# Layer norms of a four-layer network: two of four chunks scaled on VectorE, two on ScalarE

## The chip, the core and the metric

One core of a Trainium2 chip runs the whole program in one launch. The metric is the device time in microseconds. The kernel before took 1282.05 us (median of three runs, 1280.99 to 1282.49).

The core has five engines with a program each, and they meet at semaphores only. TensorE (PE in the profile, PEld its weight loads) multiplies matrices, VectorE (DVE) and ScalarE (ACT) work elementwise, GpSimd (POOL) does small or spare elementwise work, and SyncE (SP) issues the DMAs. An engine runs its own program strictly in order: an instruction that waits holds up all that stand behind it on that engine.

## What is computed

The input is `x`, 2 x 1024 tokens of 128 features, float32. Eight layers follow each other, and behind each stands the same norm without parameters:

```python
def _layernorm(x, axis=-1, eps=1e-05):
    m = jnp.mean(x, axis=axis, keepdims=True)
    v = jnp.var(x, axis=axis, keepdims=True)
    return (x - m) / jnp.sqrt(v + eps)

x = _layernorm(x + _L0_attn_ref(x, ...))   # rotary attention              -> norm ln0
x = _layernorm(x + _L0_ffn_ref(x, ...))    # 8 experts, experts choose     -> ln1
x = _layernorm(x + _L1_attn_ref(x, ...))   # attention on sinks and window -> ln2
x = _layernorm(x + _L1_ffn_ref(x, ...))    # 6-bit quantised linear layer  -> ln3
x = _layernorm(x + _L2_attn_ref(x, ...))   # tree attention                -> ln4
x = _layernorm(x + _L2_ffn_ref(x, ...))    # linear layer, weights +1/-1   -> ln5
x = _layernorm(x + _L3_attn_ref(x, ...))   # graph attention, inside it a  -> ln6
                                           # norm with gamma and beta (n3)
x = _layernorm(x + _L3_ffn_ref(x, ...))    # 16 experts, tokens choose two -> ln7
```

So there are nine norms: ln0 to ln7, and n3 inside the graph attention.

## The kernel before

The tokens lie in SBUF as 16 tiles of 128 tokens by 128 features, and every norm works through them in four chunks of four tiles (`NCH = 4`, c = 0 to 3). Each layer and each norm is a `Stage` with one function per engine, and `program` strings the stages together: an engine runs its part of stage one, then of stage two, and so on. Nothing else orders the work. What an engine does in a norm therefore stands, in its program, between its part of the layer before and its part of the layer behind.

One norm (`layer_norm`, line 132) runs so:

- VectorE takes the statistics of all four chunks, one chunk after the other: four `bn_stats` (line 157), four `bn_aggr` (160), and variance plus epsilon (162).
- GpSimd makes the scale for each chunk: the power -0.5 (line 172, `rstd`), the product of mean and scale (174), and its negative (176, `shift`). Only behind the third does it raise `rstdd`.
- ScalarE scales each chunk with four instructions, `x = src * rstd + shift` (line 191), and raises `normd`.
- TensorE transposes each chunk into PSUM (line 184) where the next layer wants the features on the partitions (ln0, ln1, ln3, ln4, ln5, ln6); chunk c waits for its scaled tokens and, from c = 2, for the copy of chunk c - 2, since there are two PSUM banks.
- ScalarE copies each transposed chunk to `xT` (line 197). Its program is: scale 0, scale 1, copy 0, scale 2, copy 1, scale 3, copy 2, copy 3.

The norms ln2, n3 and ln7 have no transposes. Behind ln2 the quantised layer takes its chunks on VectorE (13 linked instructions for each chunk, lines 1399 to 1411), while GpSimd adds a bias (1439). Behind n3, VectorE multiplies by gamma (2059) and adds (2061), chunk by chunk. Behind ln7, SyncE stores each chunk (2195).

Three other steps matter. In both expert stages (`moe`, called m0 and m3), ScalarE and VectorE split `xT` in two 16-bit parts (lines 878 and 884), TensorE computes the routing (678) and then the first layer of an expert (1024), and GpSimd splits the experts' weights (974, 977, 980) and starts the accumulator (994). In m0 VectorE searches the experts' thresholds (lines 755 to 775). Ahead of the attention behind ln1, VectorE also quantises that layer's weights (1399 to 1411 on one tile).

Of the kernel before, what the change touches and what calls it, by code (L numbers as in the profile page):

```python
# [9 lines left out]
ALU = mybir.AluOpType  # L10
# [9 lines left out]
NCH = 4  # L20
# [49 lines left out]
def constants(nc, sb, sem, c_ident, c_cos, c_sin, c_tri):  # L70

    k = Stage()
    k.ident = sb("ident", [128, 128], FP32)
    k.ident16 = sb("ident16", [128, 128], BF16)
    k.identh = sb("identh", [128, 128], FP16)
    k.cos = sb.big("cos", [128, T], FP32)
    k.sin = sb.big("sin", [128, T], FP32)
    k.tri = sb("tri", [128, 3, 128], FP32)
    k.negmask = sb("negmask", [128, 128], BF16)
    k.ones16 = sb("ones16", [128, 128], BF16)  # L80
    k.lower16 = sb("lower16", [128, 128], BF16)
    k.half = sb("half_exponent", [128, NT], FP32)
    k.stats = sb("ln_stats", [128, NT, 6], FP32)
    k.mv = sb("ln_mean_var", [128, NT, 2], FP32)
    k.vareps = sb("ln_var_eps", [128, NT], FP32)
    k.rstd = sb("ln_rstd", [128, NT], FP32)
    k.shift = sb("ln_shift", [128, NT], FP32)
    k.norms = k.norms_tr = 0
    k.links = Links(sem("dve_chain"))
    shared = {}  # L90

    def share(name, count):

        if name not in shared:
            shared[name] = [sem(name), 0]
        shared[name][1] += count
        return shared[name][0], shared[name][1] - count
    k.share = share


    k.ln_sems = [sem("ln_" + w) for w in ("var_done", "pool_chain", "rstd_done", "x_done", "transposed", "xT_done")]
    k.loaded, k.tables = sem("consts_loaded"), sem("tables_loaded")


    k.params = sem("params_loaded")
    k.params_loads = 0
    k.made = sem("consts_made")
    k.MADE = 6

    def sync(sp):  # L110
        sp.dma_start(k.ident[:, :], c_ident).then_inc(k.loaded, 16)
        sp.dma_start(k.tri[:, :, :], c_tri).then_inc(k.loaded, 16)

    def load_tables(sp):
        sp.dma_start(k.cos[:, :], c_cos).then_inc(k.tables, 16)
        sp.dma_start(k.sin[:, :], c_sin).then_inc(k.tables, 16)

    def gpsimd(pool):
        nc.gpsimd.memset(k.ones16[:, :], 1.0).then_inc(k.made, 1)
        nc.gpsimd.memset(k.half[:, :], -0.5).then_inc(k.made, 1)  # L120
        pool.wait_ge(k.loaded, 32)
        nc.gpsimd.tensor_scalar(k.negmask[:, :], k.tri[:, 1, :], -1e30, None, ALU.mult).then_inc(k.made, 1)
        nc.gpsimd.tensor_copy(k.lower16[:, :], k.tri[:, 1, :]).then_inc(k.made, 1)
        nc.gpsimd.tensor_copy(k.ident16[:, :], k.ident[:, :]).then_inc(k.made, 1)
        nc.gpsimd.tensor_copy(k.identh[:, :], k.ident[:, :]).then_inc(k.made, 1)

    k.sync, k.gpsimd, k.load_tables = sync, gpsimd, load_tables
    return k
# [2 lines left out]

def layer_norm(nc, sb, sem, k, name, src, src_ready, x, xT, psum):

    s = Stage()
    stats, mv, vareps, rstd, shift = k.stats, k.mv, k.vareps, k.rstd, k.shift
    n = k.norms
    nt = k.norms_tr
    k.norms += NCH  # L140
    vard, pool_chain, rstdd, normd, trd, xTd = k.ln_sems
    if xT is not None:
        k.norms_tr += NCH

    def x_ready(eng, c):
        eng.wait_ge(normd, n + c + 1)

    def xT_ready(eng, c):
        eng.wait_ge(xTd, nt + c + 1)

    s.x_ready, s.xT_ready = x_ready, xT_ready

    def vector(dve):
        def stat(c):
            src_ready(dve, c)
            for t in range(4 * c, 4 * c + 4):
                last = nc.vector.bn_stats(stats[:, t, :], src[:, t, :])  # L157
            k.links(dve, last)
            for t in range(4 * c, 4 * c + 4):
                last = nc.vector.bn_aggr(mv[:, t, :], stats[:, t, :])  # L160
            k.links(dve, last)
            nc.vector.tensor_scalar(vareps[:, 4 * c:4 * c + 4], mv[:, 4 * c:4 * c + 4, 1], LN_EPS, None,  # L162
                                    ALU.add).then_inc(vard, 1)

        for c in range(NCH):
            stat(c)

    def gpsimd(pool):
        for c in range(NCH):
            pool.wait_ge(vard, n + c + 1)  # L170
            ts = slice(4 * c, 4 * c + 4)
            nc.gpsimd.tensor_tensor(rstd[:, ts], vareps[:, ts], k.half[:, 0:4], ALU.pow).then_inc(pool_chain, 1)  # L172
            pool.wait_ge(pool_chain, 2 * (n + c) + 1)
            nc.gpsimd.tensor_tensor(shift[:, ts], mv[:, ts, 0], rstd[:, ts], ALU.mult).then_inc(pool_chain, 1)
            pool.wait_ge(pool_chain, 2 * (n + c) + 2)
            nc.gpsimd.tensor_scalar(shift[:, ts], shift[:, ts], -1.0, None, ALU.mult).then_inc(rstdd, 1)  # L176

    def tensor(pe):
        for c in range(NCH):
            x_ready(pe, c)  # L180
            if c >= 2:
                xT_ready(pe, c - 2)
            for j in range(4):
                last = nc.tensor.transpose(psum[c % 2][:, 128 * j:128 * j + 128], x[:, 4 * c + j, :], k.ident[:, :])
            last.then_inc(trd, 1)

    def scalar(act):
        def apply(c):
            act.wait_ge(rstdd, n + c + 1)
            for t in range(4 * c, 4 * c + 4):  # L190
                last = nc.scalar.activation(x[:, t, :], src[:, t, :], ACT.Identity, scale=rstd[:, t:t + 1], bias=shift[:, t:t + 1])  # L191
            last.then_inc(normd, 1)

        def copy_transposed(c):
            if xT is not None:
                act.wait_ge(trd, nt + c + 1)
                nc.scalar.activation(xT[:, 512 * c:512 * c + 512], psum[c % 2][:, :], ACT.Copy).then_inc(xTd, 1)

        apply(0)
        for c in range(1, NCH):  # L200
            apply(c)
            copy_transposed(c - 1)
        copy_transposed(NCH - 1)

    s.vector, s.gpsimd, s.scalar = vector, gpsimd, scalar
    if xT is not None:
        s.tensor = tensor
    return s
# [1819 lines left out]
def inner_norm(nc, sb, sem, k, x, acc, gamma_d, beta_d, src_ready):  # L2028
# [7 lines left out]
    k.params_loads += 2  # L2036
    s.acc_done = sem("n3_acc_done")
    ln = layer_norm(nc, sb, sem, k, "n3", acc, src_ready, z, None, None)

    def sync(sp):  # L2040
# [30 lines left out]
def program(nc, a, out):  # L2071
    with ExitStack() as ctx:  # L2072
        sb = Buffers(ctx, nc, 144 * 1024)

        def sem(name):
            return ctx.enter_context(nc.semaphore(name))
# [5 lines left out]
        x = sb("x", [128, NT, 128], FP32)  # L2082
        xT = sb("xT", [128, N], FP32)
        acc = sb("acc", [128, NT, 128], FP32)
        k = constants(nc, sb, sem, a["c_ident"], a["c_cos"], a["c_sin"], a["c_tri"])


        inp = Stage()
        x_loaded = [sem("x%d_loaded" % c) for c in range(NCH)]
        in_tr = sem("in_tr")  # L2090
        xT_in = sem("xT_in")
        x16_up = sem("x16_upper")
        x16 = sb.big("x16", [128, 2, N], FP16)

# [20 lines left out]
        def vector(dve):  # L2115
            for c in range(NCH):
# [10 lines left out]
                                lambda eng, c: eng.wait_ge(x_loaded[c], 16), lambda eng: eng.wait_ge(xT_in, NCH), banks)  # L2127
        stages.append(att0)
        ln0 = layer_norm(nc, sb, sem, k, "ln0", acc,
                         lambda eng, c: eng.wait_ge(att0.acc_done, 120 if c < 2 else 128),  # L2130
                         x, xT, banks[0:2])
# [3 lines left out]
        def moe(name, E, F, prefix, ln, choice):  # L2135
# [6 lines left out]
            else:  # L2142
# [6 lines left out]

        ms = moe("m0", 8, 512, "L0_ffn_", ln0, True)  # L2150
        ln1 = layer_norm(nc, sb, sem, k, "ln1", acc, lambda eng, c: eng.wait_ge(ms[-1].acc_done, 4 * 8 - 3 + c),
                         x, xT, banks[0:2])
        stages += ms + [ln1]
# [106 lines left out]
```

## Time and profile before

| | |
|---|---|
| time, median of three runs | 1282.05 us |
| the profiled execution: span from the first to the last instruction | 1280.4 us |
| PE busy | 1002.9 us (78%) |
| DVE busy | 979.7 us (77%) |
| ACT busy | 778.8 us (61%) |
| POOL busy | 462.6 us (36%) |
| granted TensorE clock, mean | 0.860 of full speed |

The profiled execution is known by its span, 1280.4 us; the page gives no other time for it. The median of the runs is 1.65 us longer, which is what lies around the span.

Times in the rows count from the start of the span. A row of the timeline has the start, the time taken (from the first start to the last end where instructions were merged), engine, line, operation, the names and shapes, the count, and in brackets the idle time of that engine before it and what ended it.

No engine is busy throughout: the stages have different limits, so a share of the whole span does not say what a norm costs. That is read from the timeline of each norm.

### The profile page before, as it was taken

The page shows a single profiled execution, that of the slowest core. Times are in us where ns is not written, and L with a number is a line of the kernel's source. Part 1 is how long each engine was busy: PE and PEld are TensorE (multiplying, and loading weights), DVE is VectorE, ACT ScalarE, POOL GpSimd, SP SyncE. Part 2 cuts the span into 40 slices and gives each one's busy share as a digit, 9 for nine tenths or more (in the row PEclk, how much of TensorE's full clock was granted, in tenths as well). Part 3 has the DMA queues.
Part 4 walks back from the last instruction along what each step waited for, and adds up shares of the span by engine and source line. Part 5 has one row for each costly group of instructions (what it writes and reads, how often), then busy time and mean ns, then how long its engine had stood idle before and what let it go on. Part 6 is the DMA issues. An engine that isn't in the chain of part 4 may idle for free. (4 is left out here: it accounts for less than half of the span.)

```text
span 1280.4 us, 27624 instructions
## 1 busy us (share of the span) xinstructions
PE 1002.9 (78%) x9422; PEld 756.8 (59%) x9422; DVE 979.7 (77%) x2111; ACT 778.8 (61%) x1404; POOL 462.6 (36%) x466
## 2 busy tenths in 40 slices
PE   4999999999997698999852466656654336999995
PEld 2678788787785476677632364434443234676764
DVE  4777777777764878799767776999955776888887
ACT  3566665665665577799642248665625135788886
POOL 3444443443342722223023201544515145344442
PEclk9999999999998699999965578777766675999998
DMA  5000000000000101020000000000000000000001
GB/s 173 2 1 2 0 0 0 0 0 0 0 1 1 33 2 34 18 54 18 1 0 1 0 1 1 1 0 0 0 1 1 0 1 17 10 25 25 25 16 33
DMA packets 22097, 15.90 MB, mean 12 GB/s; under 512 B 2625, under 2 KB 20369, under 8 KB 22034
## 3 DMA queue, kind: packets, MB, share of 16 engines
q1 hardware_dynamic: 22034, 15.09, 4.0%
q8 instruction: 36, 0.59, 0.2%
q14 instruction: 27, 0.22, 0.1%
HBM read 14.03 MB, written 1.05 MB: 12 GB/s over the span
## 5 line engine op out<-in xcount | busy, mean ns | idle before, releaser
L1148 DVE TENSOR_TENSOR area<-area 128x512 f16<-128x512 f32 x256 | 183.9, 762 | 44.0 <-ACT area L1105 40.6
L1099 ACT ACTIVATE area<-psum,m_b1T 128x512 f32<-128x512 f32 x256 | 170.5, 686 | 44.3 <-DVE area L1148 24.0
L1041 PE MATMUL psum<-area 128*128 128x128 f16 x3072 | 196.5, 221 | 1.1 <-DVE acc L1162 1.1
L1041 PEld LDWEIGHTS psum<-area 128*128 128x128 f16 x3072 | 186.0, 99 | 17.8 <-issue 1.3
L1024 PE MATMUL psum<-area 128*128 128x512 f16 x768 | 190.9, 394 | 5.5 <-POOL area L980 5.5
L484 ACT ACTIVATE area<-psum,a_nmax 128x128 f32<-128x128 f32 (+2 forms) x192 | 105.0, 582 | 111.5 <-DVE a_nmax L555 97.1
L400 PE MATMUL psum<-area 128*128 128x129 f32 x1152 | 157.4, 282 | 3.2 <-DVE acc L566 1.8
L600 POOL TENSOR_TENSOR area<-area 128x512 f32<-128x512 f32 x64 | 81.2, 1269 | 213.6 <-DVE area L548 213.5
L555 DVE TENSOR_REDUCE a_nmax<-psum 128x1 f32<-128x128 f32 (+7 forms) x128 | 97.0, 758 | 70.0 <-PE psum L375 68.0
L1105 ACT ACTIVATE area<-area 128x512 f16<-128x512 f32 x256 | 149.6, 623 | 0.0
L400 PEld LDWEIGHTS psum<-area 128*128 128x128 f32 x1152 | 138.6, 192 | 13.3 <-issue 3.9
L974 POOL TENSOR_SCALAR m_w<-m_w 128x256 f32<-128x256 f32 (+1 forms) x48 | 65.6, 1366 | 216.6 <-PE psum L1041 121.1
L1024 PEld LDWEIGHTS psum<-area 128*128 128x128 f16 x768 | 72.8, 101 | 82.4 <-issue 17.8
L1669 POOL TENSOR_TENSOR area<-area 128x896 f16<-128x896 f32 x32 | 74.4, 2342 | 128.7 <-DVE area L1661 128.0
L372 PE MATMUL psum<-area 128*128 128x512 f16 (+3 forms) x576 | 115.9, 329 | 5.2 <-ACT area L456 3.6
L1703 ACT ACTIVATE area<-psum 128x1024 f32<-128x1024 f32 (+2 forms) x80 | 71.6, 942 | 52.2 <-PE psum L1606 50.5
L494 ACT ACTIVATE area<-psum 128x128 f32<-128x128 f32 (+2 forms) x192 | 87.1, 489 | 25.9 <-PE psum L386 25.9
L172 POOL TENSOR_TENSOR ln_rstd<-ln_var_eps,half_exponent 128x4 f32<-128x4 f32 x36 | 37.9, 1053 | 173.2 <-DVE ln_var_eps L162 173.0
L386 PE MATMUL psum<-ident,area 128*128 128x128 f32 x576 | 85.2, 275 | 1.8 <-ACT area L484 0.7
L1669 DVE TENSOR_TENSOR area<-area 128x1024 f16<-128x1024 f32 (+1 forms) x48 | 79.4, 1657 | 5.4 <-ACT area L1651 3.6
L1601 PE MATMUL psum<-area 128*128 (+2 forms) x192 | 63.7, 411 | 18.8 <-ACT area L1703 16.9
L372 PEld LDWEIGHTS psum<-area 128*128 128x128 f16 x576 | 55.2, 98 | 38.5 <-DVE area L548 3.7
(292 smaller groups left out, 1839.5 us busy)
## 6 DMA issues: line engine op xcount, KB each, us to landing
m_w<-L_ffn_W_in SPq DMA_DIRECT2D x16, 256.0 KB, 3.0
m_w<-L_ffn_W_in SPq DMA_DIRECT2D x32, 128.0 KB, 2.2
x<-L_attn_x_in SPq DMA_DIRECT2D x4, 256.0 KB, 5.0
out<-x SPq DMA_DIRECT2D x4, 256.0 KB, 2.3
area<-L_attn_w_aq_in SPq DMA_DIRECT2D x1, 512.0 KB, 6.1
area<-L_attn_w_ak_in SPq DMA_DIRECT2D x1, 512.0 KB, 6.8
area<-c_cos_in SPq DMA_DIRECT2D x1, 512.0 KB, 7.6
area<-c_sin_in SPq DMA_DIRECT2D x1, 512.0 KB, 8.2
```

The costliest lines, as they stand in the source:

```text
L372: last = nc.tensor.matmul(S[slot + half][:, 0:hi - lo], qT[:, qp, b, 128 * i:128 * i + 128], kT[:, kp, b, lo:hi], start=(qp + kp == 0), st ...
L386: last = nc.tensor.transpose(TR[no % 2][:, 128 * j:128 * j + 128], P[:, p % 2, 512 * g + 128 * j:512 * g + 128 * j + 128], k.ident[:, :])
L400: last = nc.tensor.matmul(o, PT[:, no % RING, j, :], vo[:, b, 4 * g + j, 0:129], start=(g == 0 and j == 0), stop=(4 * g + j == ORDER[p]))
L484: last = nc.scalar.activation(P[:, p % 2, 512 * hf:512 * hf + m], S[sl + hf][:, 0:m], ACT.Exp, bias=nmax[:, p % 2:p % 2 + 1])
L494: nc.scalar.activation(PT[:, no % RING, 0:m, :], TR[no % 2][:, 0:128 * m].rearrange("p (j q) -> p j q", j=m), ACT.Copy).then_inc(ptd, 1)
L555: nc.vector.reduce_max(nmax[:, p % 2:p % 2 + 1], pairs[p % 2][:, 0:128 * (ORDER[p] + 1)], AX.X, negate=True).then_inc(maxd, 1)
L1024: last = nc.tensor.matmul(U[n % 4], w1h[:, slot, wp, 128 * f:128 * f + 128], x16[:, xp, 512 * c:512 * c + 512], start=(wp + xp == 0), stop ...
L1041: last = nc.tensor.matmul(Y[l % 2][:, 128 * j:128 * j + 128], hT[:, l % 4, hp, f, 128 * j:128 * j + 128], w2h[:, slot, wp, 128 * f:128 * f ...
L1099: nc.scalar.activation(h32[:, n % 4, :], U[n % 4], ACT.Gelu, scale=1.0 / WS, bias=b1T[:, bass.ds(2 * FB * turn + FB * (l // 4) + f, 1)]).t ...
L1105: nc.scalar.activation(hT[:, l % 4, 0, f, :], h32[:, n % 4, :], ACT.Copy).then_inc(upper_done, 1)
L1148: nc.vector.tensor_tensor(hT[:, l % 4, 1, f, :], h32[:, n % 4, :], hT[:, l % 4, 0, f, :], ALU.subtract).then_inc(low_done, 1)
L1669: subtract(lo, P[:, e, 0:widths[e]], hi, ALU.subtract).then_inc(lower[me], 1)
```

## The change

In every norm ScalarE scales chunks 0 and 1 as before. VectorE scales chunks 2 and 3, as `(src - mean) * rstd`, with one `tensor_scalar` for each tile, behind all four statistics in its program. For these chunks GpSimd makes the power alone, and no shift. ScalarE's program becomes: scale 0, scale 1, copies 0 to 3. A reader of chunk 2 or 3 waits for two semaphores, that of ScalarE and that of VectorE. The two semaphores of the input's transposes become the norms' own, which changes no order.

```diff
     def x_ready(eng, c):
-        eng.wait_ge(normd, n + c + 1)
+        eng.wait_ge(act_done, na + min(c + 1, BY_ACT))
+        if c >= BY_ACT:
+            eng.wait_ge(dve_done, nd + c - BY_ACT + 1)
...
+        def apply(c):
+            dve.wait_ge(rstdd, n + c + 1)
+            for t in range(4 * c, 4 * c + 4):
+                last = nc.vector.tensor_scalar(x[:, t, :], src[:, t, :], mv[:, t, 0:1], rstd[:, t:t + 1],
+                                               ALU.subtract, ALU.mult)
+            last.then_inc(dve_done, 1)
+
         for c in range(NCH):
             stat(c)
+        for c in range(BY_ACT, NCH):
+            apply(c)
 
     def gpsimd(pool):
         for c in range(NCH):
             pool.wait_ge(vard, n + c + 1)
             ts = slice(4 * c, 4 * c + 4)
-            nc.gpsimd.tensor_tensor(rstd[:, ts], vareps[:, ts], k.half[:, 0:4], ALU.pow).then_inc(pool_chain, 1)
-            pool.wait_ge(pool_chain, 2 * (n + c) + 1)
-            nc.gpsimd.tensor_tensor(shift[:, ts], mv[:, ts, 0], rstd[:, ts], ALU.mult).then_inc(pool_chain, 1)
-            pool.wait_ge(pool_chain, 2 * (n + c) + 2)
+            power = nc.gpsimd.tensor_tensor(rstd[:, ts], vareps[:, ts], k.half[:, 0:4], ALU.pow)
+            if c >= BY_ACT:
+                power.then_inc(rstdd, 1)
+                continue
+            power.then_inc(shift_chain, 1)
+            pool.wait_ge(shift_chain, 2 * (na + c) + 1)
+            nc.gpsimd.tensor_tensor(shift[:, ts], mv[:, ts, 0], rstd[:, ts], ALU.mult).then_inc(shift_chain, 1)
+            pool.wait_ge(shift_chain, 2 * (na + c) + 2)
             nc.gpsimd.tensor_scalar(shift[:, ts], shift[:, ts], -1.0, None, ALU.mult).then_inc(rstdd, 1)
...
-        apply(0)
-        for c in range(1, NCH):
+        for c in range(BY_ACT):
             apply(c)
-            copy_transposed(c - 1)
-        copy_transposed(NCH - 1)
+        for c in range(NCH):
+            copy_transposed(c)
```

The first place is ScalarE at ln0, from the end of the first attention to the first expert stage; `x<-acc` is the scaling, `xT<-psum` the copy of a transposed chunk, `area<-xT` the split of the tokens. Before:

```order
L494 ACTIVATE area<-psum 128x128
L191 ACTIVATE x<-acc,ln_shift,ln_rstd 128x128 x8
L197 ACTIVATE xT<-psum 128x512
L191 ACTIVATE x<-acc,ln_shift,ln_rstd 128x128 x4
L197 ACTIVATE xT<-psum 128x512
L191 ACTIVATE x<-acc,ln_shift,ln_rstd 128x128 x4
L197 ACTIVATE xT<-psum 128x512 x2
L878 ACTIVATE area<-xT 128x512 x4
L701 ACTIVATE area<-area 128x128
```

And changed:

```order
L507 ACTIVATE area<-psum 128x128
L205 ACTIVATE x<-acc,ln_shift,ln_rstd 128x128 x8
L211 ACTIVATE xT<-psum 128x512 x4
L891 ACTIVATE area<-xT 128x512 x4
L714 ACTIVATE area<-area 128x128
L1102 ACTIVATE m_b1T<-psum 128x32
```

The last two scalings are gone from between the copies, and the four copies follow each other.

The second place is VectorE at ln2, from the last statistics into the quantised layer; `area<-x 128x16` is the first step of that layer's chunk 0. Before:

```order
L157 BN_STATS ln_stats<-x 128x6 x4
L160 BN_AGGR ln_mean_var<-ln_stats 128x2 x4
L162 TENSOR_SCALAR ln_var_eps<-ln_mean_var 128x4
L1399 TENSOR_REDUCE area<-x 128x16
L1400 TENSOR_SCALAR area<-area 128x16
L1401 RECIPROCAL area<-area 128x16
L1402 TENSOR_TENSOR area<-x,area 128x512
```

And changed:

```order
L158 BN_STATS ln_stats<-x 128x6 x4
L161 BN_AGGR ln_mean_var<-ln_stats 128x2 x4
L163 TENSOR_SCALAR ln_var_eps<-ln_mean_var 128x4
L169 TENSOR_SCALAR x<-x,ln_mean_var,ln_rstd 128x128 x8
L1412 TENSOR_REDUCE area<-x 128x16
L1413 TENSOR_SCALAR area<-area 128x16
L1414 RECIPROCAL area<-area 128x16
L1415 TENSOR_TENSOR area<-x,area 128x512
```

Eight scalings now stand between the statistics and the quantised layer's first chunk. At n3 they stand in the same way ahead of the first multiplication by gamma.

## Rows read from the trace of the kernel before

**Rows 1.** Line 191 (the norms' scaling on ScalarE), view by line: who waited for it (us, times)
```profile
  PEld psum L184: 70.6, 24
...
  DVE area L2059: 1.5, 2
```

**Rows 2.** Timeline, norm ln0: start us, us, engine, line, operation, idle before
```profile
409.20 3.25 ACT L191 ACTIVATE x<-acc,ln_shift,ln_rstd 128x128 f32<-128x128 f32 x8 [6.33 <-POOL ln_shift L176]
...
410.74 1.04 POOL L172 TENSOR_TENSOR ln_rstd<-ln_var_eps,half_exponent 128x4 f32<-128x4 f32 x1
...
410.90 1.12 PE L184 MATMUL psum<-ident,x 128*128 128x128 f32 x4 [5.44 <-ACT x L191]
...
411.48 0.17 DVE L162 TENSOR_SCALAR ln_var_eps<-ln_mean_var 128x4 f32<-128x4 f32 x1
...
412.34 1.04 POOL L172 TENSOR_TENSOR ln_rstd<-ln_var_eps,half_exponent 128x4 f32<-128x4 f32 x1
...
412.51 1.11 PE L184 MATMUL psum<-ident,x 128*128 128x128 f32 x4 [0.49 <-ACT x L191]
...
414.86 1.64 ACT L191 ACTIVATE x<-acc,ln_shift,ln_rstd 128x128 f32<-128x128 f32 x4
...
416.55 0.72 PEld L184 LDWEIGHTS psum<-ident,x 128*128 128x128 f32 x4 [1.30 <-ACT x L191]
...
417.70 0.60 ACT L197 ACTIVATE xT<-psum 128x512 f32<-128x512 f32 x1 [0.72 <-PE psum L184]
```

**Rows 3.** Groups by line and form, VectorE: count | busy us, mean ns
```profile
L2015 DVE TENSOR_TENSOR area<-area 128x128 f32<-128x128 f32 x16 | 3.4, 286 | 0.1
...
L1404 DVE TENSOR_SCALAR q_w_p<-q_w_p 128x128 f32<-128x128 f32 x1 | 0.2, 228 | 0.0
```

**Rows 4.** Timeline, tail of norm ln1
```profile
644.12 0.29 DVE L1402 TENSOR_TENSOR q_w_y<-q_w,q_w_rscale 128x128 f32<-128x128 f32 x1
644.13 1.17 POOL L172 TENSOR_TENSOR ln_rstd<-ln_var_eps,half_exponent 128x4 f32<-128x4 f32 x1
...
644.45 0.23 DVE L1403 TENSOR_SCALAR q_w_p<-q_w_y 128x128 int32<-128x128 int32 x1
```

**Rows 5.** Timeline, norm ln2 and the quantised layer behind it
```profile
682.04 6.49 ACT L191 ACTIVATE x<-x,ln_shift,ln_rstd 128x128 f32<-128x128 f32 x16 [4.33 <-POOL ln_shift L176]
...
684.39 0.68 DVE L1399 TENSOR_REDUCE area<-x 128x16 f32<-128x512 f32 x1
...
686.82 6.54 POOL L1439 TENSOR_TENSOR acc<-x,q_bias 128x512 f32<-128x512 f32 x4
687.26 1.63 DVE L1405 SCALAR_TENSOR_TENSOR area<-area 128x512 f32<-128x512 f32 x1
...
699.10 0.69 DVE L1405 SCALAR_TENSOR_TENSOR area<-area 128x512 f32<-128x512 f32 x1
```

**Rows 6.** Timeline, inner norm n3: its first and its last VectorE step
```profile
1045.34 0.69 DVE L2059 TENSOR_TENSOR area<-area,n_gamma 128x512 f32<-128x512 f32 x1
...
1051.79 0.69 DVE L2061 TENSOR_TENSOR acc<-area 128x512 f32<-128x512 f32 x1
```

**Rows 7.** Timeline, first expert stage m0
```profile
437.68 5.37 POOL L994 TENSOR_SCALAR acc<-x 128x2048 f32<-128x2048 f32 x1
...
437.73 5.35 DVE L762 TENSOR_SCALAR m_pick_bits<-m_pick_bits 128x24 int32<-128x24 int32 x1 [0.15 <-DVE m_pick_part L759]
```

**Rows 8.** Timeline, second expert stage m3
```profile
1064.72 5.36 POOL L994 TENSOR_SCALAR acc<-x 128x2048 f32<-128x2048 f32 x1
...
1065.27 5.43 DVE L884 TENSOR_TENSOR area<-xT,area 128x512 f16<-128x512 f32 x4 [7.19 <-ACT area L878]
```

**Rows 9.** Timeline, last norm ln7 and the stores
```profile
1271.23 6.45 ACT L191 ACTIVATE x<-acc,ln_shift,ln_rstd 128x128 f32<-128x128 f32 x16 [7.80 <-POOL ln_shift L176]
...
1272.90 5.18 SPq L2195 DMA_DIRECT2D out<-x  x4
```

**Rows 10.** Windows, last store: us, busy by engine, PEclk, DMA share, GB/s
```profile
1278.40:1279.80 1.40, 0.00 (x0) 0.00 (x0) 0.00 (x0) 0.00 (x0) 0.00 (x0) 0.50 0.62 187
```

More of the change, by code:

```diff
@@ L98, in constants @@
     k.share = share
-    k.ln_sems = [sem("ln_" + w) for w in ("var_done", "pool_chain", "rstd_done", "x_done", "transposed", "xT_done")]
+    k.ln_sems = [sem("ln_" + w) for w in ("var_done", "shift_chain", "rstd_done", "x_act_done", "x_dve_done", "transposed", "xT_done")]
     k.loaded, k.tables = sem("consts_loaded"), sem("tables_loaded")
@@ L137, in layer_norm @@
     stats, mv, vareps, rstd, shift = k.stats, k.mv, k.vareps, k.rstd, k.shift
-    n = k.norms
-    nt = k.norms_tr
+    BY_ACT = 2
+    n, nt = k.norms, k.norms_tr
+    na, nd = n // NCH * BY_ACT, n // NCH * (NCH - BY_ACT)
     k.norms += NCH
-    vard, pool_chain, rstdd, normd, trd, xTd = k.ln_sems
+    vard, shift_chain, rstdd, act_done, dve_done, trd, xTd = k.ln_sems
     if xT is not None:
@@ L191, in apply @@
                 last = nc.scalar.activation(x[:, t, :], src[:, t, :], ACT.Identity, scale=rstd[:, t:t + 1], bias=shift[:, t:t + 1])
-            last.then_inc(normd, 1)
+            last.then_inc(act_done, 1)
         def copy_transposed(c):
@@ L2089, in program @@
         x_loaded = [sem("x%d_loaded" % c) for c in range(NCH)]
-        in_tr = sem("in_tr")
-        xT_in = sem("xT_in")
+        in_tr, xT_in = k.ln_sems[-2:]
+        k.norms_tr += NCH
         x16_up = sem("x16_upper")
```

## The prediction

> **What bounds the kernel now.** I read the waits of the line that scales the norms first, then the timeline of one norm, then the timelines behind the other eight. The waits show what the change can reach: TensorE's weight loads stood 70.6 us, in 24 waits, for ScalarE's scaling [rows 1]. Six norms have transposes, with four chunks each, so that is every chunk of every one.
>
> In the timeline of ln0 the reader is to see a relay that ScalarE carries alone [rows 2]. Call R the start of its first scaling, 409.20. VectorE has finished the statistics of all four chunks at R+2.45 (411.48 + 0.17) and does nothing more. GpSimd starts the power of chunk 2 at R+1.54 and that of chunk 3 at R+3.14, 1.60 apart: 1.04 for the power and the rest for the shift. But ScalarE starts scaling chunk 3 only at R+5.66 and its last copy at R+8.50. So in this stretch ScalarE ends last, and the next layer begins behind it. The other norms repeat these offsets; ln2 and ln7 show the four scalings back to back, 6.49 and 6.45 [rows 5, 9].
>
> **The price of a scaling on VectorE.** No row has this instruction with two scalars from memory. The nearest, a `tensor_scalar` on a 128x128 tile, took 0.228 us; a `tensor_tensor` of that size 0.286 [rows 3]. Neighbours without a link overlap a little, so 0.17 apiece is the low end, and 0.29 the high end. I take 0.18, nearer to the row of the same operation: 0.7 for a chunk, where ScalarE needs 3.25 / 2 = 1.63 [rows 2].
>
> **A norm with transposes.** In the changed kernel:
> - The power of chunk 2 ends at R+2.58, VectorE scales chunk 2 until about R+3.4. GpSimd has no shift to make, so the power of chunk 3 runs to R+3.7 and its scaling to R+4.45.
> - TensorE transposes chunk 1 from R+3.31 as before [rows 2]. Its loads take 0.72, so chunk 2 follows at R+4.03, and its tokens are there.
> - The copy of chunk 1 now follows scaling 1 and copy 0 directly: R+3.31 + 1.11, with the hand-over R+4.46, to R+5.06. Chunk 3 needs that PSUM bank, so it is transposed from R+5.1 to R+6.2.
> - The last copy starts at R+6.3 instead of R+8.50: 2.2 us earlier.
>
> VectorE's scalings lie beside ScalarE's; chunk 3 has 0.65 to spare (R+4.45 against R+5.1). If that cover goes, each microsecond behind R+5.1 costs one.
>
> **The terms, norm by norm** (gain positive, ends in brackets):
> - ln3, ln5: nothing but the relay stands there. 2.2 each [2.0 to 2.3].
> - ln1: 2.2, less 0.1 because VectorE's work on the quantised layer's weights now stands behind its scalings and meets GpSimd's gathers: 2.1 [1.6 to 2.2].
> - ln4: 2.2, less 0.1 for GpSimd's preparation of that layer's weights, which now meets VectorE's last scaling: 2.1 [1.5 to 2.2].
> - ln0: the first expert stage soon waits for something else. VectorE's shift of the search bits started 0.05 after GpSimd's accumulator step of 5.37 and lasted 5.35, held the whole time [rows 7]. If that repeats, the stage moves only as far as GpSimd does: it loses two shifts, and its part of the norm ends at R+3.7 instead of R+4.7 (412.34 + 1.60), which is 1.0. If VectorE gets in ahead of that step, the stage gains the whole 2.2 and some of the stall. I take 1.7 [1.0 to 3.0].
> - ln6: the same in m3. VectorE's four splits took 5.43 under the accumulator step that began 0.55 earlier [rows 8]. Between 1.0 and 2.2, I take 1.6.
> - ln2: a loss. The quantised layer begins on VectorE right behind the statistics, at 684.39, R+2.35 [rows 5], and its 13 linked steps for each chunk are what that layer lasts. Two chunks of scaling, 1.4, now stand ahead, with waits for the powers of chunks 2 and 3, 0.5 together. Against it: that layer's first chunk met GpSimd's bias (four instructions from 686.82 to 693.36), and a step took 1.63 there and 0.69 later [rows 5], 0.94 more for each of four. VectorE will be at uncontended steps for part of that time, or lose one of the four: 0 to 0.9 back. I take -1.6 [-2.4 to -0.9].
> - n3: a loss too. The first multiplication by gamma stood at 1045.34, directly behind the statistics, and the last step ended at 1051.79 + 0.69 = 1052.48 [rows 6]; of these 7.14 us, 1.5 were waits for ScalarE [rows 1], which vanish. So 5.65 of work remain, but begin behind both scalings, at stats + 0.9 + 1.1 = 1047.4: end 1053.1 to 1053.4. I take -0.9 [-1.3 to -0.5].
> - ln7: the last tokens are ready at R+4.45 = 1275.7 instead of 1271.23 + 6.45 = 1277.68 [rows 9], 2.0 earlier. But three stores now come within 1.2 us. One store keeps the DMA engines for 0.62 x 1.40 = 0.87 us [rows 10]; chunk 1's is issued at R+3.28 = 1274.5, begins to move some 0.8 later as the last one did, and the other two queue: 1275.3 + 3 x 0.87 = 1278.0 at best, where the last one ended about 1279.6. 1.4 [1.0 to 2.0].
>
> The sum: 1.7 + 2.1 - 1.6 + 2.2 + 2.1 + 2.2 - 0.9 + 1.6 + 1.4 = 10.8 us. The span goes from 1280.4 to 1269.6. The median stood 1.65 above the span, so the time is 1282.05 - 10.8 = 1271.3 us.
>
> What costs nothing: the second semaphore in a reader's wait (raised long before, or the one that was waited for anyway), and the shared semaphores of the input.
>
> **A rule against the change.** In ln1, GpSimd's power ran from 644.13 to 645.30, and VectorE's `tensor_tensor` and `tensor_scalar` at 644.12 and 644.45 kept their 0.29 and 0.23 beside it, while the power took 1.17 instead of 1.04 [rows 4]. The accumulator step did hold VectorE throughout [rows 7]. So I let scalings run beside powers. The Trainium skill (SBUF — State Buffer, "Who interferes with whom") says that GpSimd and a VectorE instruction in a two-port mode take a shared port pair exclusively, and that the later one is blocked until the earlier one has finished. By that rule the accumulator row is as it should be and the power's row is not; as a mechanism it is the second rival.
>
> **Rivals.**
> 1. GpSimd is what the expert stages and ln4 wait for. For: rows 7 and 8. Against: only the first turn of each stage shows such holds. Then ln0 and ln6 give 1.0 each, ln4 and ln1 1.6, ln7 1.1, ln2 -2.0, n3 -1.1, ln3 and ln5 2.2: 7.6, so 1274.5.
> 2. The power of chunk 3, which starts as chunk 2 is released, holds VectorE for its 1.04. Chunk 2 is then scaled at R+4.5, 0.45 late for TensorE; chunk 3 at R+5.15, almost on time. Costs 0.1 in each of six norms, 0.7 each at ln2 and n3, 0.1 at ln7: 2.1, so 1273.4. Against it: rows 4.
> 3. More than forecast: in m0 VectorE slips ahead of the accumulator step (3.0), no contention at ln2 (-0.9), a free last store (2.0): 13.4, so 1268.7.
> 4. Slower: VectorE's scaling with two scalars from memory, or one that meets GpSimd, is far from its row. Until 0.31 apiece six norms hide it (2.5 us from R+2.65 to R+5.1 for eight); beyond, each norm loses eight times the excess, and ln2, n3 and ln7 lose from the first. At 0.43 the sum is 48 x 0.12 + 16 x 0.25 + 1 = 10.8: there the gain is gone. At 0.5: 9.1 + 5.1 + 2 = 16.2, so 1287. For: a step of 0.69 took 1.63 beside GpSimd [rows 5]. Against: in most norms GpSimd has only powers then.
> 5. No change: every stage behind a norm waits for something that the norm does not move. Against: the waits of rows 1 are TensorE's own.
>
> **How the numbers follow.** A measurement of this kernel can tell about 0.2%, 2.6 us, from no change. Forecast 0.49, rival 1 0.17, rival 2 0.12, rival 3 0.13, rival 5 0.04, rival 4 0.05. The first four are faster by more than that: 0.91; the same 0.04; slower 0.05. With the brackets added in part, the forecast alone spans 1269 to 1274. The range for 8 in 10 takes in rival 2, rival 1 and rival 3 nearly whole: 1267.5 to 1276.5.
>
> **What would show it.** In a norm with transposes, the last copy at R+6.3, and VectorE's eight scalings between R+2.6 and R+4.5 at 0.23 or less. At ln2, the first step of the quantised layer about 2 us behind the statistics; at n3 the first multiplication likewise, with no wait for ScalarE after it. In m0, where the shift of the search bits falls against the accumulator step. Wrong it would be if the scalings took above 0.3 apiece, if chunk 3 were the last thing that the transposes wait for, or if the stages behind ln0 and ln6 began 2 us earlier and yet ended no earlier.

## The result, and the profile after

The changed kernel took 1265.59 us (median of four runs, 1262.99 to 1267.41), the kernel before 1281.52 on the same chip: ratio 0.9879, 95% interval 0.9856 to 0.9902. Five more rounds later gave 1266.29 against 1281.66, ratio 0.9884 (0.9866 to 0.9902). So the gain is 15 to 16 us where 10.8 were forecast, and 1265.6 lies below the range. The profiled execution has a span of 1264.2 us, 16.2 less than before.

The waits of the two scaling lines answer to [rows 1]. First ScalarE's line (205), then VectorE's new line (169) with its durations:

```profile
  PEld psum L198: 55.3, 12
```

```profile
L169 DVE TENSOR_SCALAR x<-acc,ln_mean_var,ln_rstd x56: 334/344/1340, 411.7 to 1260.8; 128x128 f32<-128x128 f32 x56
...
  PE psum L198: 0.7, 2
  POOL acc L1452: 0.5, 1
```

TensorE still waits for ScalarE's two chunks (50.0 of the 55.3 us for the first, which nothing moved), but for VectorE's chunks only twice, 0.7 us together. A scaling lasts 0.344, not 0.18, and some are held up to 1.34.

The timeline of ln0 answers to [rows 2]; R is now 409.05:

```profile
409.05 3.25 ACT L205 ACTIVATE x<-acc,ln_shift,ln_rstd 128x128 f32<-128x128 f32 x8 [6.33 <-POOL ln_shift L190]
...
410.58 2.02 POOL L182 TENSOR_TENSOR ln_rstd<-ln_var_eps,half_exponent 128x4 f32<-128x4 f32 x2
...
411.66 2.81 DVE L169 TENSOR_SCALAR x<-acc,ln_mean_var,ln_rstd 128x128 f32<-128x128 f32 x8 [0.16 <-POOL ln_rstd L182]
...
412.77 1.62 POOL L987 TENSOR_SCALAR m_w<-m_w 128x512 f32<-128x512 f32 x1
...
414.57 1.08 PE L198 MATMUL psum<-ident,x 128*128 128x128 f32 x4 [0.24 <-DVE x L169]
...
415.69 0.60 ACT L211 ACTIVATE xT<-psum 128x512 f32<-128x512 f32 x1 [0.73 <-PE psum L198]
```

The scalings begin at R+2.61 and the last copy at R+6.64 instead of R+8.50. GpSimd's split of the experts' weights (1.62 us) held two scalings (0.64 and 0.71), and chunk 3 came 0.24 too late for TensorE. Of the norms with transposes only ln3 is later, at R+6.80; in ln1, ln4, ln5 and ln6 the last copy starts at R+6.31 or R+6.32.

The last norm answers to [rows 9]:

```profile
1256.35 3.25 ACT L205 ACTIVATE x<-acc,ln_shift,ln_rstd 128x128 f32<-128x128 f32 x8 [7.80 <-POOL ln_shift L190]
...
1258.02 3.52 SPq L2208 DMA_DIRECT2D out<-x  x4
...
1258.95 2.14 DVE L169 TENSOR_SCALAR x<-acc,ln_mean_var,ln_rstd 128x128 f32<-128x128 f32 x8 [0.16 <-POOL ln_rstd L182]
```

The tokens are ready at 1261.09, R+4.74, and the stores are issued in 3.52 instead of 5.18.

To see where the 16.2 us are, I cut both executions at the first statistics of each norm and compared the lengths of the stages:

| from norm to norm | before, us | change | forecast |
|---|---|---|---|
| ln0 to ln1 (m0) | 231.79 | -4.11 | -1.7 |
| ln1 to ln2 | 41.04 | -2.09 | -2.1 |
| ln2 to ln3 | 47.46 | +1.99 | +1.6 |
| ln3 to ln4 (tree attention) | 233.71 | -3.44 | -2.2 |
| ln4 to ln5 (sign layer) | 20.43 | -3.22 | -2.1 |
| ln5 to n3 | 59.35 | -2.33 | -2.2 |
| n3 to ln6 | 12.65 | +0.54 | +0.9 |
| ln6 to ln7 (m3) | 215.60 | -2.06 | -1.6 |
| ln7 to the end | 12.41 | -1.33 | -1.4 |

Three stages hold the excess: ln0 to ln1 (2.4), ln3 to ln4 (1.2) and ln4 to ln5 (1.1).

In m0, two meetings of VectorE and GpSimd changed. The first, in the kernel before, 10 us ahead of the place of [rows 7]:

```profile
426.53 2.12 POOL L991 TENSOR_TENSOR area<-area 1x1024 f16<-1x1024 f32 x1
...
427.10 1.59 DVE L755 TENSOR_TENSOR m_pick_cand<-m_pick_thr,m_pick_bits 128x24 int32<-128x24 int32 x1
```

and after, the same step (now L768) and the rows that answer to [rows 7]:

```profile
424.72 0.43 DVE L768 TENSOR_TENSOR m_pick_cand<-m_pick_thr,m_pick_bits 128x24 int32<-128x24 int32 x1
...
425.19 2.54 POOL L1004 TENSOR_TENSOR area<-area 1x1024 f16<-1x1024 f32 x1
...
434.39 0.18 DVE L775 TENSOR_SCALAR m_pick_bits<-m_pick_bits 128x24 int32<-128x24 int32 x1 [0.15 <-DVE m_pick_part L772]
434.61 6.83 DVE L1161 TENSOR_TENSOR area<-area 128x512 f16<-128x512 f32 x4
435.62 5.80 POOL L1007 TENSOR_SCALAR acc<-x 128x2048 f32<-128x2048 f32 x1
```

A step on 24 numbers in each partition took 1.59 under one GpSimd instruction, and slips ahead of it in the changed kernel. The shift of the search bits slips ahead of the accumulator step, 0.18 instead of 5.35; but the four instructions behind it are now held, 6.83 instead of 2.50. VectorE's lead over the run before is 2.01 ahead of the first meeting, 3.54 behind it, and 4.17 behind the second.

In the other two stages no wait changed that explains it; the granted clock did. That is the first of the sources below.

### The profile page after: what moved, and what is told of

The parts are those of the page before. It is cut to its first block and busy times, and to the rows that moved or that the text cites. A ratio compares the mean times of both kernels' runs of the same rounds, so it can differ in the third digit from the quotient of the medians.

```text
span 1264.2 us, 27599 instructions
## 1 busy us (share of the span) xinstructions
PE 994.6 (79%) x9422; PEld 754.4 (60%) x9422; DVE 998.6 (79%) x2183; ACT 751.5 (59%) x1332; POOL 451.2 (36%) x430
## 5 line engine op out<-in xcount | busy, mean ns | idle before, releaser
L1161 DVE TENSOR_TENSOR area<-area 128x512 f16<-128x512 f32 x256 | 186.8, 773 | 44.1 <-ACT area L1118 40.6
L1614 PE MATMUL psum<-area 128*128 (+2 forms) x192 | 60.8, 395 | 21.1 <-ACT area L1716 19.2
```

What stands on the lines that cost most here:

```text
L1161: nc.vector.tensor_tensor(hT[:, l % 4, 1, f, :], h32[:, n % 4, :], hT[:, l % 4, 0, f, :], ALU.subtract).then_inc(low_done, 1)
```

## The experiments

Three sources were possible for the excess: the clock that TensorE was granted in the two profiled executions, the meetings of VectorE and GpSimd, or norms that are worth more than forecast. Each expectation sets two theories against each other and numbers them for its own run alone. Times without an interval are single executions, so they are read by stage, not by their totals.

**Each kernel once more, unchanged** (before_again and after_again).

> The kernel before, unchanged, profiled once more. Stages are counted from the first statistics of one norm to those of the next. Theory A (the gain beyond the forecast is 2.4 us from collisions of VectorE and GpSimd in the first expert stage and about 3.2 us from where the granted TensorE clock falls, at the end of the tree attention and in the sign layer): ln0 to ln1 again 231.8 us within 0.3; ln3 to ln4 (233.7) and ln4 to ln5 (20.4) may come out up to 2.3 and 1.0 shorter, and if they do the granted clock is 1.0 there. Theory B (a norm with transposes is worth more than 2.2 us, clock and collisions have no part): all stages within 0.3 of the first profile.

> The changed kernel, unchanged, profiled once more. First profile: ln0 to ln1 227.7, ln1 to ln2 38.95, ln2 to ln3 49.4, ln3 to ln4 230.3, ln4 to ln5 17.2, ln5 to n3 57.0, n3 to ln6 13.2, ln6 to ln7 213.5 us. Theory A: ln0 to ln1 within 0.3; ln3 to ln4 anywhere from 230.3 to 232.5 and ln4 to ln5 from 17.2 to 18.2, longer where the clock is 0.5 in the same place. Theory B: all within 0.3.

The kernel before took 1276.16 us this time (1279.59 in the run beside it). ln0 to ln1 was 2.30 shorter, where at most 0.3 was expected, and ln3 to ln4 3.14 shorter; the part ahead of ln0 0.97 shorter, ln6 to ln7 0.36 longer, the other six stages within 0.01. The changed kernel took 1269.23: ln3 to ln4 1.28 longer, ln4 to ln5 1.04 longer, ln5 to n3 0.81 shorter, ln6 to ln7 1.00 longer than in its first profile. The same instructions differ by up to 3 us in a stage, so theory B fell; theory A had the clock's part, but not that m0 varies too. The windows over the last 48 matmuls of the tree attention (line 1646 of the kernel before 32 times, line 1640 16 times) show by what. Columns: window, its length, busy time of PE, PEld, DVE, ACT and POOL, granted clock, DMA share, GB/s. First the kernel before, twice:

```profile
944.50:961.00 16.50, 11.96 (x48) 10.07 (x48) 3.74 (x11) 2.39 (x4) 0.00 (x0) 0.50 0.00 0
```

```profile
941.70:955.00 13.30, 8.39 (x48) 6.92 (x48) 4.08 (x15) 2.39 (x4) 0.00 (x0) 0.82 0.00 0
```

then the changed kernel, its first profile and after_again:

```profile
939.00:954.00 15.00, 9.72 (x48) 8.09 (x48) 4.45 (x17) 2.39 (x4) 0.27 (x1) 0.70 0.00 0
```

```profile
939.50:955.00 15.50, 11.05 (x48) 9.26 (x48) 3.65 (x10) 2.39 (x4) 0.00 (x0) 0.59 0.00 0
```

The same 48 matmuls keep TensorE 11.96 us at the lower level throughout (0.50, that is 1.2 GHz) and 8.39 where most of the window was granted the upper one (2.4 GHz). The change is not needed for it: the shortest of the four is a run of the kernel before. Against the first profile of before, the first profile after has 2.25 of its 3.44 us here (the 48 took 12.46 us instead of 14.71). The next window, over the last four transposes of ln4 and the first 33 matmuls of the sign layer, before and after:

```profile
971.00:982.00 11.00, 6.74 (x37) 5.99 (x35) 7.17 (x20) 0.60 (x1) 5.11 (x5) 0.77 0.01 2
```

```profile
961.00:972.00 11.00, 5.15 (x37) 4.28 (x35) 8.63 (x26) 0.90 (x2) 6.09 (x5) 0.97 0.01 1
```

Here the clock rose earlier in the first profile after. In after_again it rose later again, and ln4 to ln5 was shorter than before by 2.18 only, the norm's own size.

**m0 without two of its long GpSimd steps** (quiet_before and quiet_after: the same edit in either kernel). Both kernels leave out the split of the second bias and the accumulator's start, so these parts are missing from their result.

```diff
-            chain(nc.gpsimd.tensor_scalar(b2[:, :], b2[:, :], WS, None, ALU.mult), 2)
-            chain(nc.gpsimd.tensor_copy(b2h[0:1, :], b2[:, :]), 3)
-            chain(nc.gpsimd.tensor_tensor(b2h[32:33, :], b2[:, :], b2h[0:1, :], ALU.subtract), 4)
+            for n in (2, 3, 4):
+                chain(nc.gpsimd.memset(b2h[0:1, 0:4], 0.0), n)
...
-            begin_acc()
+            nc.gpsimd.memset(acc[:, 0, 0:4], 0.0).then_inc(prepared, 1)
```

> The kernel before, without two pieces of GpSimd's work in the first expert stage (the split of the second bias, and the start of the accumulator from x, so those parts are left out of the result). Alone it serves the pair with quiet_after. Theory A: VectorE's held steps (the search's candidates 1.59, the shift of the search bits 5.35) fall to about 0.2 to 0.4, and ln0 to ln1 becomes 4 to 8 us shorter than 231.8.

> The changed kernel, with the same two pieces of GpSimd's work left out. Theory A (1.9 of the 4.1 us that ln0 to ln1 gained are the norm, the rest collisions that these two pieces cause): ln0 to ln1 is 1.5 to 2.5 us shorter than in quiet_before. Theory B (the norm itself gives it all): 3.8 to 4.4 us shorter, as between the two kernels.

ln0 to ln1 fell by 10.22 us in the kernel before and by 6.28 in the changed one: these two kinds of steps, the clock included (27.3 us of the stage at half clock instead of 41.0, and 30.7 instead of 37.6), cost more than any norm. The difference of the pair in this stage was 0.17 only, which neither theory gave. Behind the places of both meetings quiet_after led by 1.3 to 1.6, where the changed kernel led by 4.17: that fits theory 1. From 448 on it led by 3.17 (a stretch of half clock lay at 440.5 to 443.9 in quiet_before and at 433.6 to 437.0 in quiet_after), and behind 498 it lost 3.1 in two stretches of half clock (498.4 to 501.8 and 529.1 to 532.6) that quiet_before did not have. As a test of the stage's length it is inconclusive; it shows what such a stretch costs, 1.6 and 1.5 us.

**ln2 and n3 back to ScalarE alone** (all_but_ln2_n3).

```diff
-def layer_norm(nc, sb, sem, k, name, src, src_ready, x, xT, psum):
+def layer_norm(nc, sb, sem, k, name, src, src_ready, x, xT, psum, BY_ACT=2):
...
-    ln = layer_norm(nc, sb, sem, k, "n3", acc, src_ready, z, None, None)
+    ln = layer_norm(nc, sb, sem, k, "n3", acc, src_ready, z, None, None, BY_ACT=4)
...
-                         x, None, None)
+                         x, None, None, BY_ACT=4)
```

> The changed kernel, but in ln2 and n3 ScalarE scales all four chunks as before. Theory 1 (each norm's term is local, what is lost there is lost for good): ln2 to ln3 comes back from 49.45 to 47.5 us (within 0.1) and n3 to ln6 from 13.19 to 12.65, no other stage changes by more than the granted clock does from one execution to the next, and the kernel is 2.5 us faster than the changed one on the same chip (ratio to before lower by 0.002). Theory 2 (the loss at ln2 is only a shift of a wait, since the quantised layer's second chunk ran uncontended in the changed kernel): ln2 to ln3 stays above 48.5 and the kernel gains less than 1 us.

ln2 to ln3 came back to 47.43 us and n3 to ln6 to 12.64, the kernel before's to 0.02: theory 1. Median 1263.22 (1259.74 to 1265.69), ratio to before 0.9856 (0.9834 to 0.9878), 3.1 less than the changed kernel's 1266.29. The two norms are 2.5 of it; in the profiled run ln0 to ln1 was also 3.4 shorter than in the first profile after, with 27.3 us of it at half clock instead of 37.6, and ln3 to ln4 2.2 longer.

**The changed kernel in five rounds** (after_five).

> The changed kernel unchanged, in five rounds against the kernel before. Theory 1 (the sum of the norms' terms, 10 to 12 us, is the gain, and 2 to 5 us of the 15.9 that were measured came from where the granted TensorE clock fell in those runs): median gain 10 to 14 us, ratio 0.989 to 0.992, single runs of each kernel spread over 5 us. Theory 2 (the change itself gains what the forecast lacked, in the two stages behind ln0 and ln3): gain 15 to 17 us, ratio 0.987 to 0.988, in every round.

The median gain was 15.4 us, ratio 0.9884 (0.9866 to 0.9902): theory 1's 10 to 14 is missed. Theory 2's "in every round" is missed too: two of six runs were at 1269.4 and 1269.7, the other four at 1265.2 to 1266.6; the eleven of before, on the same chip, ran from 1276.09 to 1283.07. In the profiled run of these (1269.66), ln0 to ln1 was 3.85 shorter than before, as in the first profile, and the tail of the tree attention gave 0.9 instead of 2.25. So each theory holds for a part: m0's gain repeats, the tail's does not.

**TensorE kept at work ahead of ln4's transposes** (before_warm4).

```diff
+        if name in k.warm:
+            pe.wait_ge(k.loaded, 32)
+            for i in range(k.warm[name]):
+                nc.tensor.transpose(k.spare[:, 0:128], k.ident[:, :], k.ident[:, :])
...
+        k.warm, k.spare = {'ln4': 26}, banks[7]
```

> The kernel before, with 26 more transposes of the identity matrix into a spare PSUM bank on TensorE ahead of ln4's own, in the time in which TensorE waits for that norm. Theory 1 (the sign layer gains because TensorE's clock is up when it begins, which the changed kernel got from a shorter wait): the granted clock is 1.0 from the first product of the sign layer and ln4 to ln5 falls from 20.43 to 18.9 to 19.7 us. Theory 2 (the gain there beyond the norm's 2.1 comes from the norm itself): 20.4, within 0.2. No other stage moves by more than the clock does between two executions.

ln4 to ln5 was 20.35, so theory 2's number, but not by its reason. Windows with the columns of above:

```profile
962.00:968.00 6.00, 2.50 (x19) 1.78 (x17) 3.09 (x23) 5.19 (x14) 5.34 (x13) 1.00 0.00 0
968.00:972.00 4.00, 2.24 (x10) 1.49 (x10) 0.29 (x1) 3.17 (x8) 0.72 (x2) 0.57 0.00 0
```

The clock did rise, and fell again while TensorE waited for ScalarE's relay (busy 2.50 of 6 us); the sign layer began at half clock as ever. The test missed its aim.

**The accumulator step in four pieces** (before_acc4).

```diff
-            nc.gpsimd.tensor_scalar(acc[:, :, :].rearrange("p t d -> p (t d)"), x[:, :, :].rearrange("p t d -> p (t d)"),
-                                    times_x, None, ALU.mult).then_inc(prepared, 1)
+            for c in range(NCH):
+                last = nc.gpsimd.tensor_scalar(acc[:, 4 * c:4 * c + 4, :].rearrange("p t d -> p (t d)"),
+                                               x[:, 4 * c:4 * c + 4, :].rearrange("p t d -> p (t d)"), times_x, None, ALU.mult)
+            last.then_inc(prepared, 1)
```

> The kernel before, with GpSimd's accumulator step of each expert stage in four instructions of a quarter each (about 1.35 us apiece) instead of one of 5.36. Theory 1 (VectorE is held as long as one large GpSimd instruction lasts, and the first turn of the first expert stage pays for it): VectorE's shift of the search bits takes 1.5 us or less instead of 5.35, and ln0 to ln1 is 1 to 4 us shorter than in a run of the kernel before with the same stretches of granted clock; ln6 to ln7 0 to 2 us shorter. Theory 2 (VectorE and GpSimd only change places, the stage waits for the sum of both): VectorE's shift is short, but ln0 to ln1 is within 0.7 us of the kernel before with the same clock.

```profile
437.79 6.39 POOL L995 TENSOR_SCALAR acc<-x 128x512 f32<-128x512 f32 x4
...
437.84 0.59 DVE L762 TENSOR_SCALAR m_pick_bits<-m_pick_bits 128x24 int32<-128x24 int32 x1 [0.15 <-DVE m_pick_part L759]
438.47 2.91 DVE L1150 TENSOR_TENSOR area<-area 128x512 f16<-128x512 f32 x4
```

The shift took 0.59 instead of 5.35 [rows 7], and ln0 to ln1 was 7.09 shorter. Up to the step, both runs agree to 0.01 us apart from a shift of 0.12; behind it this one is 4.04 ahead of that shift (3.92 + 0.12), and 3.0 more a few us later. For those, 9 us from the same place of the program on: the kernel before, with the first work that TensorE gets there, and then its window and that of this kernel:

```profile
447.91 0.62 PE L766 MATMUL psum<-m_pick_part,m_pick_ones 128*128 128x24 f32 x2 [4.49 <-DVEq L761]
```

```profile
447.20:456.00 8.80, 8.09 (x64) 6.92 (x65) 5.49 (x13) 3.02 (x6) 0.00 (x0) 0.62 0.01 2
```

```profile
443.00:452.00 9.00, 8.85 (x113) 6.99 (x112) 7.23 (x16) 7.07 (x14) 1.18 (x1) 0.95 0.01 3
```

In the kernel before, TensorE stood idle for 4.49 us behind the held VectorE, was granted 0.5 from 447.0 to 453.8, and did 64 matmuls where it now does 113. So in this pair the hold was paid twice: 4 us at once, and 3 in the stretch of half clock behind it, which the run without the hold does not have. That the hold brings the stretch rests on this pair and on best, below. Theory 1: without the clock the gain is at the top of its 1 to 4. ln6 to ln7, whose accumulator step was cut too, was 0.49 shorter, no more than the 0.44 of ln0_only, which has the step in one piece.

**The changed norm in ln0 alone** (ln0_only), **in ln4 and ln5 alone, and in ln3 to ln5** (ln4_ln5_only, ln3_ln4_ln5_only); the edit is BY_ACT=4 in the other calls.

> The changed norm in ln0 alone, ScalarE alone in the other eight. Theory 1 (the stage behind ln0 gains 2.0 from the norm and 1.9 because VectorE's and GpSimd's instructions in the first expert stage meet at other places): ln0 to ln1 3.5 to 4.3 us shorter than in a run of the kernel before with the same dips of the granted clock (each dip of 3.4 us at half clock that one has and the other lacks is worth 1.7), and ln1 to ln3 and ln5 to the end unchanged within 0.1 (ln6 to ln7 within 0.6). Theory 2 (the additional 1.9 comes from other norms or is the clock alone): 1.9 to 2.3 shorter.

Its lead in m0 was 1.87 behind the norm, 3.40 behind the first meeting and 4.03 behind the second (each less the 0.18 that it started ahead); with all nine norms changed the three are 1.86, 3.39 and 4.02. Then came 1.2 from a shorter stretch of half clock at 447, -1.6 from one at 478 that only this run has, and 1.6 and 1.8 from those at 508 and 539 that only before has: 6.98 in all, 4.0 without the four. ln1 to ln3 were within 0.01, ln6 to ln7 within 0.44: theory 1.

> The changed norm in ln4 and ln5 alone. In four runs with the change ln4 to n3 was 5.3 to 5.6 us shorter, 2.18 of it in each norm and about 1.0 where a stretch of full granted clock covered matmuls that ran at half clock in every run of the kernel before. Theory 1 (the rest comes from these two norms, since the stretches of half and full clock behind a norm follow from when TensorE worked): ln4 to n3 again 5.0 to 5.7 us shorter, nothing else beyond 0.1 except where clock dips differ. Theory 2 (the rest came from the shift that the earlier stages bring): 4.2 to 4.6 shorter.

ln4 to ln5 was 2.23 and ln5 to n3 2.18 shorter, 4.41: theory 2, the two norms and nothing more. My theory 1 fell.

> The changed norm in ln3, ln4 and ln5 alone. With ln4 and ln5 alone, ln4 to n3 was 4.41 us shorter, 2.2 for each norm; with all nine norms changed it was 5.3 to 5.6. Theory 1 (the other 1.0 needs the shift of the tree attention that ln3's shorter norm gives): ln4 to n3 5.2 to 5.7 shorter, and ln3 to ln4 1.2 or more shorter, of which about 1.2 to 1.7 is the norm. Theory 2 (the 1.0 is a matter of where the stretches of full clock happen to lie, and needs the shift of the stages ahead of ln3): ln4 to n3 4.4 shorter, within 0.2.

ln4 to n3 was 4.59 shorter: theory 2 again. ln3's norm gave 1.7 at its end, of which 0.85 was left where the tail of the tree attention begins; that tail then ran at 0.81 and took 11.14 us instead of 14.71, so that ln3 to ln4 was 4.42 shorter with a third of the change.

**What the runs point to** (best): ScalarE alone in ln2 and n3, the changed norm elsewhere, the accumulator step in four pieces.

> ScalarE alone in ln2 and n3, the changed norm elsewhere, and the accumulator step of both expert stages in four GpSimd instructions. Theory 1 (in the changed kernel the accumulator step still holds VectorE, now in a copy of 4.11 us instead of in the shift of the search bits, and TensorE's clock falls behind it): no VectorE instruction beside that step takes more than 2 us, the offset against the same kernel with the step in one piece is -2.5 to -4.5 us behind the step, the stretch of half clock that followed it (443.3 to 446.7 there) is shorter or gone, and the median is 1257 to 1261, ratio to before 0.981 to 0.984. Theory 2 (with VectorE's shift ahead of the step the hold has become harmless): within 1 us of the kernel with the step in one piece (1263.2).

```profile
433.56 4.23 DVE L1165 TENSOR_TENSOR area<-area 128x512 f16<-128x512 f32 x4
...
434.58 6.45 POOL L1010 TENSOR_SCALAR acc<-x 128x512 f32<-128x512 f32 x4
```

Against all_but_ln2_n3, which has the step in one piece: the four instructions took 4.23 instead of 6.83 (none above 1.60), the lead behind the step grew by 1.9 and the half clock behind it (443.3 to 446.7) was gone, another 1.9. Median 1255.28 (1252.81 to 1263.28), ratio 0.9815 (0.9786 to 0.9844): 20 to 27 us below the kernel before. By the medians it is 11 below the changed one, which was measured on another chip. The lead was short of theory 1's 2.5 to 4.5 behind the step and within it (3.8) with the clock; the median is below its 1257.

## Why the prediction was wrong, point by point

- **The relay** was read rightly. ScalarE ended last, the last copy came at R+6.3 in ln1 and ln5, and ln1, ln4, ln5 gave 2.0 to 2.2 each.
- **The price of a scaling** was not. 0.18 was taken from the nearest rows; it lasts 0.344, above the 0.3 that the prediction gave as a sign of being wrong, and eight take 2.14 with the wait for the second power in it (n3 and ln7). A chunk is 1.07 us, not 0.7. The 0.65 that chunk 3 had to spare covered this, and rival 4's point of 0.31 apiece was not reached, since they start 0.26 apart; only where GpSimd holds a scaling besides (ln0, ln3) does TensorE wait, 0.7 us in all.
- **ln6 and ln7**: 1.7 and 1.3 for 1.6 and 1.4. Rival 1, by which m0 and m3 move only as far as GpSimd does, would have had 1.0 at ln0 and ln6; both gave more, ln6 by the mean of runs that lie up to 1.1 apart.
- **ln3** was to give 2.2 because "nothing but the relay stands there". VectorE's last two scalings met GpSimd's preparation of the key mask (1.34 and 1.15 instead of 0.344), and chunk 3 came 0.42 too late:

```profile
729.32 1.21 POOL L1563 MEMSET area<- 128x128 f16 x2
...
730.78 1.09 PE L198 MATMUL psum<-ident,x 128*128 128x128 f32 x4 [0.42 <-DVE x L169]
```

  The term was 1.7 at the last copy, and 0.85 to 1.25 of it was left at the tail of the tree attention; the sum below takes 1.1.
- **ln2** lost 1.98 for 1.6 forecast. Its rows answer to [rows 5]:

```profile
678.25 5.01 DVE L169 TENSOR_SCALAR x<-x,ln_mean_var,ln_rstd 128x128 f32<-128x128 f32 x8
...
679.16 3.76 POOL L1452 TENSOR_TENSOR acc<-x,q_bias 128x512 f32<-128x512 f32 x3
...
683.18 0.67 DVE L1412 TENSOR_REDUCE area<-x 128x16 f32<-128x512 f32 x1
...
686.66 0.69 DVE L1418 SCALAR_TENSOR_TENSOR area<-area 128x512 f32<-128x512 f32 x1
```

  The scalings take the holds of GpSimd's bias that the first quantising steps took before (5.01 for eight), and those steps then run at 0.69 instead of 1.63. The forecast had both, in other sizes.
- **n3** lost 0.54 for 0.9. The rows answer to [rows 6]:

```profile
1032.21 2.14 DVE L169 TENSOR_SCALAR area<-acc,ln_mean_var,ln_rstd 128x128 f32<-128x128 f32 x8 [0.15 <-POOL ln_rstd L182]
1034.26 0.69 DVE L2072 TENSOR_TENSOR area<-area,n_gamma 128x512 f32<-128x512 f32 x1
...
1038.97 0.69 DVE L2074 TENSOR_TENSOR acc<-area 128x512 f32<-128x512 f32 x1
```

  Gamma begins right behind the scalings and never waits, as forecast.
- **Rival 2**, the power that holds VectorE: in n3 the two powers ran from 1031.13 to 1033.15, and of the eight scalings from 1032.21 to 1034.35 four began beside the second power; none lasted above 0.348. By the rule of the Trainium skill (SBUF — State Buffer, "Who interferes with whom"), between GpSimd and a VectorE instruction in a two-port mode the one that starts first keeps the shared port pair for its whole instruction; the power's rows do not bear that out. The rows of the bias (scalings of 1.29 and 1.30 in ln2) do, and that of the accumulator step in the kernel before (5.35 beside 5.37); in the changed kernel a VectorE instruction that this step held for 4.11 ended 1.2 ahead of the step's end.
- **The term of ln0, 1.7, is the first step that failed.** The forecast named both ends (GpSimd sets the stage, or VectorE slips ahead, 3.0) and took a value between them, for one meeting. There were two, and VectorE slipped ahead at both: 3.84, the mean stage of three runs of the changed kernel (227.83 us) against four with the old ln0 (231.67), with 13.6 us at half clock behind the two meetings in each. ln0_only shows that it is ln0's change alone that brings it. Of the other runs with the same m0, one with the old ln0 had 10.2 us at half clock there (229.49) and two with the new one had 6.8 (224.24 and 224.81); with them the means differ by 4.7, so 0.9 more goes by the clock here. This is rival 3's mechanism, larger than its price of 3.0.
- **The second is a term that is not in the sum at all**: "the span goes from 1280.4 to 1269.6" lets everything outside the norms keep its time. It does not, because TensorE's granted clock does not keep its places: the eleven executions of the kernel before spread over 7 us, where the prediction took 2.6 us for what can be told from no change. From ln3 to n3, six runs with the old norms there took 309.64 to 313.93 us, mean 312.5, and seven with the changed ones 303.59 to 306.74, mean 305.1: a gain of 7.3, of which the norms are 5.5 (1.1 + 2.2 + 2.2). The other 1.8 differ from run to run by more than their size. The sign layer shows it best: ln4 to ln5 took 17.2 or 17.3 us in the four runs with the changed ln4 whose clock rose 9.5 us behind ln4's first statistics, and 18.2 or 18.3 in the four where it rose 12 to 15 behind them.

The sum with measured terms is 3.8 + 2.0 - 2.0 + 1.1 + 2.2 + 2.2 - 0.5 + 1.7 + 1.3 = 11.8 (ln6 from means of five runs and seven, 214.0 and 215.7); with 1.8 for the clock between ln3 and n3 13.6, and with 0.9 in m0 14.5, inside the 12.6 to 17.2 that the ratio of the five rounds allows around 14.9. So the forecast's 10.8 was short by 1.0 in its own terms (+2.1 at ln0, -1.1 at ln3; that the others cancel is luck), and by 2 to 4 in the clock. Whether these are a property of the change or of where its stages fall stays open: with ln3 to ln5 changed alone, ln3 to n3 was 9.0 shorter, as in the first profile after, but at the tail of the tree attention and not in the sign layer.

## What to carry to other kernels

Before costing a moved step at nothing or between two ends, list every long instruction of GpSimd that it is moved past and the VectorE step that will stand beside each; a hold there was worth more than the whole norm, and cutting the long instruction is an edit of its own. Give a forecast a term for TensorE's clock wherever TensorE pauses, as wide as the same stage varies between executions of the same kernel, and profile the kernel before twice to learn that width. A step that gains in seven places and loses in two is better made a parameter of the place.

## What the runs showed of the hardware

- A `tensor_scalar` of 128x128 f32 with two scalars from memory took 0.344 us, next to 0.228 with constants [rows 3]; in a row of eight they follow each other about 0.26 apart.
- A GpSimd instruction of 2.12 us on one partition held a VectorE step on 128x24 integers for 1.59 instead of 0.43; powers of 1.04 us on 128x4 held none of the scalings of n3.
- The granted clock fell to 0.5 behind a pause of TensorE and came back at other places in other executions of the same program; each such stretch in m0's later turns cost 1.5 to 1.8 us. The Trainium skill (TensorE: Matmul & The Clock Gate, "What's actually happening") says that the default is the lower clock, that activity releases it, and that when it does so varies between runs. These runs agree: the same 48 matmuls took 11.96 or 8.39 us.
